# Reordering the seams of a six-stage attention and expert kernel

## The edit

On TensorE the first gate transposes of both feed-forward stages come behind the closing steps of the attention before them: only the first hidden block stays ahead. On VectorE the first norms of l2 and l3 and the choice of experts of f3 are queued earlier; in f2 the choice and the gate weights come one mark later. On GpSimd the first copy of l1 comes two steps of l0 earlier, the first two norms of f2 are cut in three pieces each, laid between the steps of l2, and the gate power of f2 comes one mark later. Two loops leave more steps written out, so that their parts can be interleaved.

```diff
@@ -269,9 +269,7 @@
                 until(f, "lg")
                 until(k, (B + 1, 1))
                 pe.wait_ge(cs["exp"][2], B)
-                until(f, (0, 1))
-                until(k, (B + 1, 2))
-                until(f, (0, 2))
+                until(f, (0, 0))
                 finish(k)
                 pe.wait_ge(cs["exp"][3], B)
                 pe.wait_ge(sk["gc"], B)
@@ -293,11 +291,11 @@
                 until(b, half)
                 pe.wait_ge(sa["lo"], 2 * half)
                 until(g, "x")
-                until(b, (half + 1, "s"))
+                until(b, (half + 1, "pt"))
                 until(g, "lg")
                 until(b, (half + 2, "pt"))
                 pe.wait_ge(sa["qklo"], 2 * half)
-                until(g, (0, 1))
+                until(g, (0, 0))
                 finish(b)
                 pe.wait_ge(sa["exp"], 2 * half)
                 pe.wait_ge(sa["ptc"], 2 * half)
@@ -335,25 +333,25 @@
                 until(z, half)
                 until(a, 0)
                 finish(z)
-                until(a, (half, "max"))
+                until(a, half - 2)
                 until(k, "norm")
-                until(a, (half + 1, "max"))
+                until(a, half)
                 until(k, (0, 1))
                 until(a, half + 1)
                 until(k, (0, 2))
                 finish(a)
-                until(k, (B - 1, 2))
+                until(k, (B - 1, 0))
                 until(f, "norm0")
                 until(k, (B - 1, 3))
                 until(f, "norm1")
                 until(k, (B, 1))
                 until(f, "lo")
-                until(k, (B, 3))
+                until(k, (B + 1, 0))
                 until(f, "chosen")
-                until(k, (B + 1, 0))
+                until(k, (B + 1, 1))
                 until(f, "gates")
                 finish(k)
-                until(f, (NC - 1, 1))
+                until(f, (NC - 2, 1))
                 until(b, "norm")
                 until(f, (NC - 1, 2))
                 until(b, 0)
@@ -364,8 +362,10 @@
                 until(g, "norm0")
                 until(b, half - 1)
                 until(g, "norm1")
+                until(b, half)
+                until(g, "lo")
                 until(b, (half + 1, "max"))
-                until(g, "lo")
+                until(g, "chosen")
                 until(b, half + 1)
                 until(g, "gates")
                 finish(b)
@@ -374,18 +374,26 @@
             @block.gpsimd
             def _(pool):
                 z, a, k, f, b, g = (x.gpsimd(pool) for x in (l0, l1, l2, f2, l3, f3))
-                until(z, half - 1)
+                until(z, half - 3)
                 pool.wait_ge(s0["c_in"], 32)
                 until(a, 0)
-                until(z, half)
+                until(z, half - 1)
                 until(a, 1)
                 finish(z)
                 finish(a)
+                until(k, (B - 1, 1))
+                until(f, ("centred", 0))
                 until(k, (B - 1, 2))
+                until(f, ("half", 0))
+                until(k, (B - 1, 3))
                 until(f, "norm0")
-                until(k, (B - 1, 3))
+                until(k, (B, 1))
+                until(f, ("centred", 1))
+                until(k, (B, 2))
+                until(f, ("half", 1))
+                until(k, (B, 3))
                 until(f, "norm1")
-                until(k, (B, 3))
+                until(k, (B + 1, 0))
                 until(f, "gap")
                 finish(k)
                 finish(f)
@@ -786,7 +794,7 @@
                 need(pool, s_["t1"], s - 1)
                 low(ds(L1_COLS + s * PIECE, PIECE), s + 2)
             yield s
-        yield from walk(pool, 3, PAIRS - 1, PAIRS + 2, step)
+        yield from walk(pool, 3, PAIRS - 3, PAIRS + 2, step)
     return Phase(tensor, scalar, vector, gpsimd, sync), s_
 
 
@@ -807,6 +815,22 @@
     nc.vector.tensor_scalar(mv[:, 0:nt, 0], mv[:, 0:nt, 0], 0.5, None, ALU.mult).then_inc(s_aggr, 1)
     dve.wait_ge(s_aggr, 4 * k)
     nc.vector.tensor_tensor(ve[:, 0:nt], mv[:, 0:nt, 1], mv[:, 0:nt, 2], ALU.add).then_inc(s_var, 1)
+
+
+def layer_norm_pieces(nc, pool, T, b, nt, mv, ve, rstd, xc, xd, neg_half, s_rstd, s_cent, s_xd, k):
+
+    nc.gpsimd.tensor_tensor(rstd[:, 0:nt], ve[:, 0:nt], neg_half[:, 0:nt], ALU.pow).then_inc(s_rstd, 1)
+    nc.gpsimd.tensor_tensor(xc[:, 0:nt, :], T[:, ds(b * nt, nt), :], mv[:, 0:nt, 0:1].to_broadcast([P, nt, C]),
+                            ALU.subtract).then_inc(s_cent, 1)
+    yield "centred", b
+    pool.wait_ge(s_rstd, k)
+    pool.wait_ge(s_cent, k)
+    for j in range(2):
+        last = nc.gpsimd.tensor_tensor(xd[:, 0:nt, j, :], xc[:, 0:nt, :],
+                                       rstd[:, 0:nt].unsqueeze(2).to_broadcast([P, nt, C]), ALU.mult)
+        if j == 0:
+            yield "half", b
+    last.then_inc(s_xd, 1)
 
 
 def layer_norm_apply(nc, pool, T, b, nt, mv, ve, rstd, xc, xd, neg_half, s_rstd, s_cent, s_xd, k):
@@ -1019,7 +1043,7 @@
             norm(0, 0)
             norm(1, 1)
             yield "norm"
-        yield from walk(dve, 4, PAIRS - 2 if normed else PAIRS, PAIRS + 3, step)
+        yield from walk(dve, 4, PAIRS - 2, PAIRS + 3, step)
 
     def gpsimd(pool):
         def step(s, p):
@@ -1636,6 +1660,12 @@
             layer_norm_apply(nc, pool, T, c, TC, mv[p], ve[p], rstd[p], xc[p], xd[p], neg_half,
                              s_["rstd"], s_["cent"], s_["xd"], c + 1 + before)
 
+        def first_norm(c, p):
+            wait(pool, "var", c + 1)
+            wait(pool, "xt", c - 1)
+            yield from layer_norm_pieces(nc, pool, T, c, TC, mv[p], ve[p], rstd[p], xc[p], xd[p], neg_half,
+                                         s_["rstd"], s_["cent"], s_["xd"], c + 1 + before)
+
         def gap(c):
             wait(pool, "dm", c + 1)
             wait(pool, "w2", c)
@@ -1648,9 +1678,9 @@
                 norm(c + 2, p)
             yield c
 
-        norm(0, 0)
+        yield from first_norm(0, 0)
         yield "norm0"
-        norm(1, 1)
+        yield from first_norm(1, 1)
         yield "norm1"
         gap(0)
         yield "gap"
```

## What the kernel has to compute

```python
x = x + conv_attention_0(groupnorm(x))      # linear attention, 4 heads
x = conv_attention_1(x)                     # gamma * softmax(q k^T) v + x
t = tokens(x)                               # (16, 256, 64)
t = t + attn_2(layernorm(t))                # 8 query heads, one shared key and value
t = t + ffn_2(layernorm(t))
t = t + attn_3(layernorm(t))                # one head, biases
t = t + ffn_3(layernorm(t))

def ffn(x):                                 # 8 experts, two weighted per token
    top_w, top_i = top_k(x @ Wg + bg, 2)
    w_dense = sum(one_hot(top_i, 8) * softmax(top_w))
    for e in range(8):
        out += w_dense[:, e] * (gelu(x @ W1[e] + b1[e]) @ W2[e] + b2[e])
```

## The kernel as it stood

| | us |
|---|---|
| median of 3 runs | 782.97 |
| range of the runs | 780.78 to 787.08 |
| profiled execution, its time | 785.61 |
| its span | 783.8 |
| PE busy in the span | 715.6 (91%) |
| ACT busy | 501.6 (64%) |
| DVE busy | 482.9 (62%) |
| POOL busy | 211.9 (27%) |

### One profiled run, no edit

One profiled execution on the slowest core, in us unless ns is written; L12 is line 12 of the kernel. 1 busy time (PEld: TensorE's weight loads), 2 busy tenths in 40 slices (PEclk: granted clock), 3 DMA queues, 4 the chain that ended last, 5 costly groups with the idle time before them and its releaser, 6 DMA issues.

```text
span 783.8 us, 14107 instructions
## 1 busy us (share of the span) xinstructions
PE 715.6 (91%) x4100; PEld 446.7 (57%) x4100; DVE 482.9 (62%) x1517; ACT 501.6 (64%) x1276; POOL 211.9 (27%) x381
## 2 busy tenths in 40 slices
PE   2799689889999999987999999977897999999997
PEld 1377579765666666654444555435787545454443
DVE  4589568647777777774555555444797255555542
ACT  1477347647888888874666666653675366666664
POOL 0147630014344444451111111014341011111100
PEclk9899769769999999999999999997898799999999
DMA  8600000000000000000000000000000000000000
GB/s 210 160 2 1 0 1 2 0 1 1 2 0 0 0 0 0 0 2 1 0 1 1 0 0 0 2 1 0 2 0 1 1 8 7 8 7 0 8 7 14
DMA packets 3397, 8.84 MB, mean 11 GB/s; under 512 B 404, under 2 KB 2840, under 8 KB 2968
## 3 DMA queue, kind: packets, MB, share of 16 engines
q1 hardware_dynamic: 3352, 8.29, 4.0%
HBM read 7.24 MB, written 1.05 MB: 11 GB/s over the span
## 4 chain that ended last, share of the span: by engine, by line
PE 78%; DVE 9%; issue 4%; POOL 3%; DMA 3%; ACT 3%; SPq 1%; POOLq 0%; DVEq 0%; ACTq 0%
PE psum L1416 17%; PE psum L1405 10%; PE psum L1105 8%; PE psum L1406 8%; PE psum L1118 7%; PE psum L923 3%; DMA w_raw<-weights 3%; PE psum L1400 2%; PE psum L875 2%; PE psum L1424 2%; PE psum L1092 2%; PE psum L883 1%; DVE sa_sm L973 1%; PE psum L1377 1%; PE psum L890 1%
## 5 line engine op out<-in xcount | busy, mean ns | idle before, releaser
L1485 ACT ACTIVATE ff_h<-psum,par 128x512 f32<-128x512 f32 x256 | 174.4, 688 | 119.7 <-PE psum L1406 118.1
L1416 PE MATMUL psum<-ff_h,par 128*64 128x512 f32 x512 | 139.6, 624 | 0.1
L1192 ACT ACTIVATE l_pr<-psum,l_nm 128x256 f32<-128x256 f32 x256 | 118.4, 481 | 18.2 <-DVE l_nm L1224 18.1
L1405 PE MATMUL psum<-ff_xh,w_hl 128*128 128x512 f32 x256 | 115.9, 453 | 1.8 <-DVE T L1003 1.2
L1406 PE MATMUL psum<-ff_xl,w_hl 128*128 128x512 f32 x256 | 102.5, 400 | 0.0
L1582 DVE TENSOR_TENSOR ff_part<-psum,ff_yb 128x512 f32<-128x512 f32 x48 | 33.2, 692 | 97.3 <-ACT ff_yb L1475 96.9
L1405 PEld LDWEIGHTS psum<-ff_xh,w_hl 128*128 128x128 f32 x256 | 49.2, 192 | 75.3 <-ACT ff_h L1485 67.1
L1221 DVE TENSOR_REDUCE l_sm<-psum 128x4 f32<-128x1024 f32 x64 | 78.1, 1220 | 20.4 <-PE psum L1105 19.4
L1118 PE MATMUL psum<-l_pr,l_wz 128*64 128x256 f32 x512 | 70.0, 395 | 7.4 <-POOL l_wz L1283 7.4
L1105 PE MATMUL psum<-l_kk,l_qq 64*128 64x256 f32 x512 | 75.1, 413 | 1.6 <-ACT l_pr L1192 1.6
L1642 POOL TENSOR_TENSOR ff_ex<-euler,ff_dm 128x4 f32<-128x4 f32 x16 | 16.1, 1008 | 206.8 <-DVE ff_dm L1513 206.8
(11 more groups left out here) (219 smaller groups left out, 1378.7 us busy)
## 6 DMA issues: line engine op xcount, KB each, us to landing
w_raw<-weights SPq DMA_DIRECT2D x2, 1508.0 KB, 17.4
par<-small SPq DMA_DIRECT2D x1, 1213.5 KB, 23.1
xf<-x_feat SPq DMA_DIRECT2D x8, 128.0 KB, 2.9
T<-x_tok SPq DMA_DIRECT2D x1, 1024.0 KB, 7.4
out<-T SPq DMA_DIRECT2D x8, 128.0 KB, 1.9
con<-consts SPq DMA_DIRECT2D x1, 292.0 KB, 20.8
con<-consts SPq DMA_DIRECT2D x1, 207.5 KB
w_raw<-weights SPq DMA_DIRECT2D x2, 96.0 KB
```

The lines of the kernel that those rows point to most:

```text
L1192: last = nc.scalar.activation(pr[c][:, u, :], unit(c % 2, u), ACT.Exp, bias=nm[c][:, u:u + 1], scale=SCALE, accum_out=z[c][:, u:u + 1])
L1405: nc.tensor.matmul(HP[i % 2], w, xh[p][:, :], start=True, stop=False)
L1416: nc.tensor.matmul(Y[g % 2][u * C:(u + 1) * C, :], w2[:, b * C:(b + 1) * C], f["h"][(2 * m + u) % 4][:, :], start=(m % HB == 0), stop=(m % ...
L1485: nc.scalar.activation(f["h"][j % 4][:, :], HP[j % 2], ACT.Gelu, bias=b1[:, block_of(j):block_of(j) + 1]).then_inc(s_["gelu"], 1)
```

## Measured

The kernel now needs 3.8% less time.

The change makes the kernel faster. In the runs made with it, the kernel before had a median of 785.03 us (780.78 to 787.09) and the changed one took 753.22, 754.04 and 755.35 us. A fourth run of it, disturbed, took 2183.15 us; it is in the median of 754.69 and left out of the ratio. The ratio of the times is 0.9617, with a 95% interval of 0.9571 to 0.9664, some 30 us.

A forecast was written before the change was run, and what follows sets the result against it. TensorE was taken to set the pace, with the chain of waits 78% PE. From 782.97 us, 17.6 of waits and 3 more (4 of clock less 1 for new waits) gave about 762 us, range 755 to 770.

The forecast's parts named there:

- The bound: Whole kernel: TensorE sets the pace, chain of waits 78% PE; its gaps at the seams between stages lie on the path.
- The sum of the waits: Six gaps of TensorE at the seams: 10.7 us for early operands and norm pieces, 4 and 2.9 more, together 17.6 us saved.
- 2.3 at l0/l1: Before the second stage: 2.32 us wait for the first copy on GpSimd, behind an update of T and a weight piece, goes.
- 1.9 at l1/l2: Before the L2 attention: 1.89 us wait for its first norm goes, since the norm is queued earlier.
- 1.6 and 4 at l2/f2: Last steps of L2: 1.56 us wait behind a whole norm goes; of the 4.44 us before the last weighing, 4 saved.
- 4.9 at f2/l3: Before the L3 attention: 4.88 us, shown as issue but ending as the first norm's product lands, goes.
- 2.9 at l3/f3: End of the L3 attention: 2.92 us at the gate transposes ahead of its last product goes, as they now come behind it.
- the clock term: Slow stretches behind the gaps: if most gaps vanish, part of these goes too, 1 us at each of four seams, 4 in all.
- The allowance for new costs: No place named: 1 us given back for new waits.
- The slow case: VectorE's choice delays PE 4.4 us per seam, low clock follows, early norms don't help: 5 x 4.4 minus 10.7, about 794 us; slower 0.02.

## Looking back

### Why the prediction came out too high

The prediction was 762 us, in a range of 755 to 770; the kernel took 754.69. The direction was right, the size was not: 21 us were forecast, 30 measured. The forecast took the idle time out of six gaps of TensorE, added a little for the TensorE clock, which falls behind such gaps, and gave back a little for new waits.

- **The bound was right.** TensorE's gaps at the seams lay on the path: taking idle time out of them shortened the span by as much and more.
- **The sum of the waits was right, in part by luck.** The forecast counted 17.6 us: 2.3 at l0/l1, 1.9 at l1/l2, 1.6 and 4 at l2/f2, 4.9 at f2/l3, 2.9 at l3/f3. The traces show 17.0 us less idle time in the five stretches: 2.0, 3.2, 5.2, 4.6, 2.0. At l1/l2 the new order on VectorE also cut a wait of 1.40 us for the low half of x to 0.17, which the forecast had not counted; at l0/l1 and l3/f3 part of the gap moved to another wait (at l0/l1 one of 1.55 us grew to 2.65). One seam too low and four too high nearly cancel.
- **The step that failed is the clock term.** The forecast gave "1 us at each of four seams, 4 in all", read from one product that took 2.06 us before a gap of 2.92 us and 3.52 behind it. Busy time in the four stretches from l1/l2 on fell by 15.6 us for the same instructions: 7.0, 1.2, 3.4, 4.0. Two things were wrong in the reading. One slow product is only a part of a slow stretch: behind the 1.89 us gap ahead of L2 the kernel before ran at half speed for nearly 16 us (granted clock 0.50 from 148 to 164 us of its trace). And the gap that was read was not the only one with a slow stretch at its seam: the clock had been at 0.50 once before it, behind a wait of 1.90 us that the forecast did not count, where eight transposes took 1.92 us instead of 1.09. The term should have been the time lost over all slow stretches at the seams; at the lower clock a weighing of eight products took 1.97 us instead of 1.08, so nearly half of the busy time of such a stretch is lost.
- **The allowance for new costs, 1 us, was near.** 0.8 us came back in f2 and 0.4 in l2. In l1's body the instructions took 1.5 us longer at a lower clock, but in a trace with the same order in l1 they took 36.1 us at a clock of 0.99 instead of 38.8 at 0.89, so this is no fixed cost.
- **The slow case was added up wrongly.** It took 22 us of new waits less all 10.7 us saved, for 794 us, but 6.8 of these are the early norms that it assumes not to help, and it added nothing for the low clock; by its own condition it is 801 us or more. Nothing like it happened.
- **That the clock is a cause of its own** was shown by filling four of the gaps of the kernel before with idle transposes, its order and waits untouched: 7.8 us faster at the median (ratio 0.9899, 0.9869 to 0.9930). In the four stretches the kernel's own instructions took 11.5 us less in the trace of that kernel, while idle time and filler together were 0.9 us more than the idle time before. The Trainium skill, in "TensorE: Matmul & The Clock Gate", section "HAM oscillation — how this bites in real kernels", describes the pattern: TensorE waits between two groups of matmuls, the gate drops its clock, and the next group starts slow. The trace agrees: with the choice of experts put back ahead of the closing steps, the same weighing took 1.97 us instead of 1.08 behind a 4.43 us wait.

So the main cause of the 30 us is this. Work that TensorE needs at the start of each stage, and at the end of L2 and L3, was queued earlier or ahead of the choice of experts on VectorE and GpSimd, so TensorE stood still for 17.0 us less at the seams, and since it stood still less its clock stayed up and its instructions there took 15.6 us less. By parts, from medians: the early first operands of l1, L2 and L3 alone, put into the kernel before, brought 15.7 us; taken out of the changed kernel one at a time, the choice's new place was worth 8.1, the norms in three pieces 1.6 and the gate transposes behind the closing steps 1.5. The last two are no larger than what differs between runs. What isn't settled is the exact share of the clock: idle time and clock fell together in every run but the filled one, and the filler could not reach every gap.

### What to carry to other kernels

Price a gap of TensorE, where it is the bounding engine, twice: its own length, and the time lost over the slow stretch behind it, read from windows of granted clock until it is back at 1.00, not from one instruction. Look also for shorter waits than the one that stands out: here the clock fell behind them too. A seam is best cleared of all its waits together. Where two stages meet, queue the next stage's first operands on the side engines as soon as their inputs exist, and long chains of small operations behind whatever the bounding engine waits for next.

### What the hardware showed that was not expected

The clock fell behind gaps much shorter than the 4 to 5 us ones. Behind 1.89 us ahead of l2, and within 2 us behind one of 1.72 us in the kernel whose other gaps were filled, products ran at the lower level (1.2 GHz). It also fell behind two short waits in a row, with no longer gap before them: early in l2 the changed kernel waits 1.07 and 1.32 us, and the same eight products take 2.08 us instead of 1.14.

```profile
150.07 1.14 PE L1129 MATMUL psum<-l_kk,l_qq 64*128 64x256 f32 x8
...
154.67 0.41 PE L1155 MATMUL psum<-con,l_xd 128*128 128x128 f32 x2 [1.07 <-DVE T L1027]
...
158.02 2.08 PE L1129 MATMUL psum<-l_kk,l_qq 64*128 64x256 f32 x8 [1.32 <-ACT l_pr L1216]
```

Yet in the kernel before, waits of 1.37 and 1.56 us near 346 and 350 us passed with 1.00 throughout. What tells the two cases apart is not shown.

The cost of the same gap differs between runs. The start of l3 has one order and 6.5 to 7.0 us of idle time in the changed kernel and in five others that queue the norm early, yet the stretch took 48.7 to 51.2 us, with PE busy from 42.2 to 44.2 at clocks of 0.93 to 0.87. The order of the kernel before at l1/l2 took 55.4 us in one trace and 51.9 in another, with 0.4 us between their idle times. A difference of 1 to 3 us at one seam is within that, and only medians or several stretches can settle it.
